# Rearranged turns of ScalarE and VectorE, and GpSimd's output scatter one turn later, in a mixture-of-experts block

**Trace summary.** The page is one execution under the profiler, slowest core; times in us unless marked ns, Lnnn a source line. Parts: engine busy times, 40 slices in busy tenths (PEclk is TensorE's granted clock), DMA queues, the critical chain, the costliest instruction groups (busy, mean ns, idle before and its releaser), DMA issues. The chain is left out here.

```text
span 1047.0 us, 22343 instructions
## 1 busy us (share of the span) xinstructions
PE 866.7 (83%) x5989; PEld 794.9 (76%) x5990; DVE 652.4 (62%) x1737; ACT 479.3 (46%) x879; POOL 422.9 (40%) x407
## 2 busy tenths in 40 slices
PE   6899996499978989988559998888888898988940
PEld 5777785378867878877559988888888898988930
DVE  5787874577857768776825555565555555555541
ACT  4665541144433443544345555554455555545420
POOL 3625201104224143143303555545555555555532
PEclk9999998589989989999869999989999999999975
DMA  8020002102112022022661222423333332334421
GB/s 287 28 81 1 1 1 97 64 1 84 46 39 84 1 84 78 6 84 84 218 213 49 79 82 82 125 77 79 79 82 80 81 76 63 71 71 82 86 46 33
DMA packets 64378, 78.51 MB, mean 75 GB/s; under 512 B 23089, under 2 KB 52746, under 8 KB 64176
## 3 DMA queue, kind: packets, MB, share of 16 engines
q0 software_dynamic: 21568, 35.20, 13.4%
q1 hardware_dynamic: 41392, 41.12, 12.6%
q10 hardware_dynamic: 1344, 1.31, 0.4%
HBM read 45.44 MB, written 41.55 MB: 83 GB/s over the span
## 5 line engine op out<-in xcount | busy, mean ns | idle before, releaser
L1668 PE MATMUL psUp<-eT,wup 128*128 128x256 f32 x1632 | 210.2, 290 | 52.7 <-issue 37.6
L1668 PEld LDWEIGHTS psUp<-eT,wup 128*128 128x128 f32 x1632 | 203.6, 197 | 59.3 <-issue 59.3
L1690 PE MATMUL psE<-wdn,gTh 128*128 128x256 f32 x1088 | 198.1, 285 | 0.0
L1690 PEld LDWEIGHTS psE<-wdn,gTh 128*128 128x128 f32 x1088 | 168.7, 192 | 0.0
L1690 PE MATMUL psE<-wdn,gTl 128*128 128x256 f32 x544 | 153.4, 282 | 0.0
L1786 DVE TENSOR_TENSOR gTl<-gu,gTh 128x512 fp32r<-128x512 f32 x136 | 93.8, 690 | 85.1 <-ACT gTh L1744 46.3
L1739 ACT ACTIVATE gu<-psUp,ubias 128x256 f32<-128x256 f32 x272 | 113.9, 470 | 61.7 <-PE psUp L1668 52.7
L1905 POOL DMA_INDIRECT shared_part<-ys,widx x68 | 71.4, 1050 | 128.8 <-ACT ys L1752 61.2
L1912 POOL DMA_INDIRECT out<-fin,oidx x68 | 110.3, 1622 | 30.8 <-issue 19.2
L1036 PE MATMUL psU<-h2T,su 128*128 128x512 f32 x384 | 107.3, 416 | 8.4 <-ACT gf L1118 7.3
L1894 POOL DMA_INDIRECT gx<-shared_part,meta x68 | 76.1, 1120 | 93.9 <-DMA shared_part<-ys,widx 64.8
(11 more groups left out here) (264 smaller groups left out, 1437.9 us busy)
## 6 DMA issues: line engine op xcount, KB each, us to landing
hin<-expert_in SPq DMA_DIRECT2D x36, 256.0 KB
X<-in_L_attn_x SPq DMA_DIRECT2D x8, 512.0 KB, 7.6
shared_part<-prow SPq DMA_DIRECT2D x8, 512.0 KB, 5.7
out<-X SPq DMA_DIRECT2D x8, 512.0 KB
shared_part<-sh SPq DMA_DIRECT2D x7, 512.0 KB
raw_up<-in_L_ffn_up_w SPq DMA_DIRECT2D x3, 1024.0 KB
raw_dn<-in_L_ffn_down_w SPq DMA_DIRECT2D x3, 1024.0 KB, 9.4
expert_in<-prow SPq DMA_DIRECT2D x8, 272.0 KB, 6.2
```

The lines of the kernel that those rows point to most:

```text
L1668: mm = nc.tensor.matmul(psU[:, c, (m % 2) * TR:(m % 2 + 1) * TR], wup[s][:, a, k, m * P:(m + 1) * P], eT[:, u, b, k], start=(n == 0), stop ...
L1690: mm = nc.tensor.matmul(psE[:, u, h * C:(h + 1) * C], (gTh, gTl)[a][:, u, m, h * P:(h + 1) * P], wdn[s][:, b, m], start=(n == 0), stop=(n ...
```

**Starting point.**

| what | value |
|---|---|
| median of 3 runs | 1057.31 us (1053.12 to 1057.32) |
| profiled execution, its own time | 1048.7 us |
| span of the profile | 1047.0 us |
| busy: PE, PEld | 866.7 us (83%), 794.9 us (76%) |
| busy: DVE, ACT, POOL | 652.4 us (62%), 479.3 us (46%), 422.9 us (40%) |
| up product psUp of the expert stage | 210.2 us busy, 1632 matmuls |
| down product psE | 198.1 + 153.4 us busy, 1632 matmuls |
| output scatter (out<-fin,oidx) | 110.3 us busy, 68 issues of 1622 ns |
| scatter of parts (shared_part<-ys,widx) | 71.4 us busy, 68 issues of 1050 ns |
| gather (gx<-shared_part,meta) | 76.1 us busy, 68 issues of 1120 ns |
| mean granted TensorE clock | 0.934 of full speed |

**Task.**

```python
h = _layernorm(x) * (1 + cb) + sb
scores = sigmoid(h @ gate_w + bias)
top_scores, top_idx = top_k(scores, 2)              # two of 8 experts for each token
top_scores = top_scores / (sum(top_scores) + 1e-6)
w = zeros((T, E)).at[arange(T)[:, None], top_idx].add(top_scores)
up = einsum('th,ehi->tei', h, up_w) + up_b          # 256 -> 1024
hact = gelu(up)
eo = einsum('tei,eih->teh', hact, down_w) + down_b  # 1024 -> 256
combined = einsum('teh,te->th', eo * 0.1, w)
shared = (gelu(h @ sw_up + sb_up) @ sw_down + sb_down) * 0.1
out = shared + combined
out = out / (max(abs(out), axis=-1) + 1e-6)
x = x + gb * out
```

**Patch.** On ScalarE and VectorE the high and low halves of tile j + 2 are written before the last of the four chunks of tile j + 1 and no longer after it. ScalarE's scaling (part_out) and VectorE's bias add (result) of a tile move from the end of its turn to the start of the next turn, behind the reads of the tables for that turn. Whether a new expert comes is read once in a turn and not twice, and the table of weight sets only where one comes. The index work (targets) comes before the second part of the new expert's weights. On GpSimd the output scatter of tile j - 1 now stands between the scatter of tile j and the gather for tile j + 1; before, the output scatter of tile j stood behind that gather. Four turns and not two are written out ahead of the loop.

```diff
@@ ...
 
     def tiles(eng, body, last=None):
 
-        body(0, 0, True, 0)
-        body(1, 1, True, 0)
-        with eng.Fori(1, FULL // 2 - 1) as i:
+        for j in range(4):
+            body(j, j % 2, True, j // 2)
+        with eng.Fori(2, FULL // 2 - 1) as i:
             body(2 * i, 0, True, i)
             body(2 * i + 1, 1, True, i)
         body(FULL - 2, 0, True, FULL // 2 - 1)
@@ ...
 
         @block.scalar
         def _(act):
-            def ahead(j, which):
-
-                e = entry(act, ntab, j, E - 1)
-                k = entry(act, ktab, j, E)
-                with act.If_ne(act.to_reg(e), 0):
+            def ahead(j, new, which):
+
+                with act.If_ne(act.to_reg(new), 0):
+                    k = entry(act, ktab, j, E)
                     slot = entry(act, stab, j, 2)
                     if later(j, 1):
                         wait(act, ey_mm, j)
@@ ...
                 act.wait_ge(ht_mm, j + 1)
                 nc.scalar.copy(eT[:, u, 0].rearrange("p k n -> p (k n)"), psH[:]).then_inc(ht_hi, 1)
 
-            def gelu(j, u):
-                e = entry(act, etab, j, E - 1)
-                if later(j, FULL) and isinstance(j, int):
-                    with needed(act, j):
-                        chunks(j, u, e)
-                else:
-                    chunks(j, u, e)
+            def chunk(j, u, e, c):
+                wait(act, eu_mm, MC * j + c + 1)
+                if later(j, 1) or c >= 2:
+                    wait(act, eu_lo, MC * j + c - 1)
+                for m in range(2):
+                    nc.scalar.activation(gu[:, c % 2, m], psU[:, c, m * TR:(m + 1) * TR], ACT.Gelu,
+                                         bias=ubias[:, bass.ds(e * MK + 2 * c + m, 1)]).then_inc(eu_g, 1)
+                act.wait_ge(eu_g, MK * j + 2 * c + 2)
+                if later(j, 2):
+                    act.wait_ge(ey_mm, j - 1)
+                nc.scalar.copy(gTh[:, u, 2 * c:2 * c + 2], gu[:, c % 2]).then_inc(eu_hi, 1)
 
             def chunks(j, u, e):
+
                 for c in range(MC):
-                    wait(act, eu_mm, MC * j + c + 1)
-                    if later(j, 1) or c >= 2:
-                        wait(act, eu_lo, MC * j + c - 1)
-                    for m in range(2):
-                        nc.scalar.activation(gu[:, c % 2, m], psU[:, c, m * TR:(m + 1) * TR], ACT.Gelu,
-                                             bias=ubias[:, bass.ds(e * MK + 2 * c + m, 1)]).then_inc(eu_g, 1)
-                    act.wait_ge(eu_g, MK * j + 2 * c + 2)
-                    if later(j, 2):
-                        act.wait_ge(ey_mm, j - 1)
-                    nc.scalar.copy(gTh[:, u, 2 * c:2 * c + 2], gu[:, c % 2]).then_inc(eu_hi, 1)
-
-            def part_out(j, u, i):
-                e = entry(act, etab, j, E - 1)
+                    if c == MC - 1:
+                        high(j + 1, 1 - u)
+                    chunk(j, u, e, c)
+
+            def part_out(j, u, i, e):
                 wait(act, ey_ev, j + 1)
                 if later(j, 2):
                     wait(act, w_st[u], 32 * i)
@@ ...
                     nc.scalar.activation(ys[:, u, h], yc[:, h], ACT.Copy, scale=meta[:, u, h, bass.ds(e + 1, 1)]
                                          ).then_inc(y_ok, 1)
 
+            def last(j):
+
+                part_out(j - 1, 1 - j % 2, (j - 1) // 2, entry(act, etab, j - 1, E - 1))
+
             def body(j, u, more, i):
-                ahead(j, (0,))
+                new = entry(act, ntab, j, E - 1)
                 if more:
-                    gelu(j + 1, 1 - u)
-                    high(j + 2, u)
-                ahead(j, (1,))
-                part_out(j, u, i)
+                    e1 = entry(act, etab, j + 1, E - 1)
+                if later(j, 1):
+                    part_out(j - 1, 1 - u, i - 1 + u, entry(act, etab, j - 1, E - 1))
+                ahead(j, new, (0,))
+                if more and isinstance(j, int) and j + 1 >= FULL:
+                    with needed(act, j + 1):
+                        chunks(j + 1, 1 - u, e1)
+                    with unneeded(act, j + 1):
+                        high(j + 2, u)
+                elif more:
+                    chunks(j + 1, 1 - u, e1)
+                ahead(j, new, (1,))
 
             high(0, 0)
-            gelu(0, 0)
-            high(1, 1)
-            tiles(act, body)
+            chunks(0, 0, entry(act, etab, 0, E - 1))
+            tiles(act, body, last)
 
         @block.vector
         def _(dve):
-            def ahead(j, which):
-                e = entry(dve, ntab, j, E - 1)
-                k = entry(dve, ktab, j, E)
-                with dve.If_ne(dve.to_reg(e), 0):
+            def ahead(j, new, which):
+
+                with dve.If_ne(dve.to_reg(new), 0):
+                    k = entry(dve, ktab, j, E)
                     slot = entry(dve, stab, j, 2)
                     for s in range(2):
                         with dve.If_eq(dve.to_reg(slot), 1 - s):
@@ ...
                 nc.vector.scalar_tensor_tensor(widx[:, u], sec[:], float(BIG), half, ALU.mult, ALU.add).then_inc(ix_ok, 1)
                 nc.vector.scalar_tensor_tensor(oidx[:, u], sec[:], -float(BIG), tok, ALU.mult, ALU.add).then_inc(ix_ok, 1)
 
-            def result(j, u, i):
-                e = entry(dve, etab, j, E - 1)
+            def result(j, u, e):
                 wait(dve, ey_mm, j + 1)
                 if later(j, 1):
                     wait(dve, y_ok, 2 * j)
                 nc.vector.tensor_tensor(yc[:], psE[:, u].rearrange("p (h c) -> p h c", c=C),
                                         dbias[:, bass.ds(e, 1), :].broadcast_to([P, 2, C]), ALU.add).then_inc(ey_ev, 1)
 
-            def total(j, u, landed):
-                e = entry(dve, etab, j, E - 1)
+            def total(j, u, landed, e):
                 wait(dve, g_in[u], landed)
                 if later(j, 1):
                     wait(dve, s_ok, 2 * j)
@@ ...
                     gated(j - 1, 1 - u)
                 if more:
                     low_g(j + 1, 1 - u, 2)
-                if more:
-                    low_g(j + 1, 1 - u, 3)
+
+            def start(j, u, i):
+                e = entry(dve, etab, j - 1, E - 1)
+                result(j - 1, 1 - u, e)
+                total(j - 1, 1 - u, 32 * i + 32 * u, e)
 
             def last(j):
 
-                u, i = j % 2, j // 2
-                total(j - 1, 1 - u, 32 * i + 32 * u)
-                end(j, u, False)
+                start(j, j % 2, j // 2)
+                end(j, j % 2, False)
 
             def body(j, u, more, i):
+                new = entry(dve, ntab, j, E - 1)
                 if later(j, 1):
-                    total(j - 1, 1 - u, 32 * i + 32 * u)
-                ahead(j, (0,))
+                    start(j, u, i)
+                ahead(j, new, (0,))
                 if more and isinstance(j, int) and j + 1 >= FULL:
                     with needed(dve, j + 1):
                         end(j, u, True)
+                        low(j + 2, u)
+                        low_g(j + 1, 1 - u, MC - 1)
                     with unneeded(dve, j + 1):
                         end(j, u, False)
+                        low(j + 2, u)
                 else:
                     end(j, u, more)
-                if more:
-                    low(j + 2, u)
-                ahead(j, (1,))
+                    if more:
+                        low(j + 2, u)
+                        low_g(j + 1, 1 - u, MC - 1)
                 targets(j, u, i)
-                result(j, u, i)
+                ahead(j, new, (1,))
 
             low(0, 0)
             for c in range(MC):
+                if c == MC - 1:
+                    low(1, 1)
                 low_g(0, 0, c)
-            low(1, 1)
             dve.wait_ge(db_in, 16)
             dve.wait_ge(io_ok, 1)
             tiles(dve, body, last)
@@ ...
                     first = bass.IndirectOffsetOnAxis(ap=widx[:, u, h:h + 1], axis=0)
                     nc.gpsimd.indirect_dma_start(out=sx_half[:, :], out_offset=first, in_=ys[:, u, h], in_offset=None,
                                                  bounds_check=2 * N - 1, oob_is_err=False).then_inc(w_st[u], 16)
+                if later(j, 1):
+                    finish(j - 1, 1 - u)
                 if not isinstance(j, int) or j + 1 < FULL:
                     gather(j + 1, 1 - u, i + u)
+                if isinstance(j, int) and j >= FULL - 2:
+                    wait(pool, w_st[u], 32 * i + 32)
+                    wait(pool, o_st[1 - u], 32 * i + 32 * u)
+
+            def finish(j, u):
                 wait(pool, f_s, 2 * j + 2)
                 for h in range(2):
                     token = bass.IndirectOffsetOnAxis(ap=oidx[:, u, h:h + 1], axis=0)
                     nc.gpsimd.indirect_dma_start(out=out[0], out_offset=token, in_=fin[:, u, h], in_offset=None,
                                                  bounds_check=N - 1, oob_is_err=False, compute_op=ALU.add).then_inc(o_st[u], 16)
```

(10 more changed lines are left out.)

**Predicted.** The prediction expected TensorE to become the limit, at 12.4 us a turn instead of 13.73 us; 28 turns save 37 us, less a few for turns with weight splits, giving 1023 us, range 1008 to 1046 us.

**Effect.** Change in run time: +2.2%.

| | before | after |
|---|---|---|
| median | 1055.17 us (1052.03 to 1057.53, 10 runs) | 1077.79 us (1073.89 to 1082.16, 9 runs) |
| ratio, 95% interval | | 1.0216 [1.0192, 1.0239] |
| span of the profiled execution | 1047.0 us | 1079.3 us |
| first to last bias add (yc) of the expert stage | 558.97 to 1019.14: 460.17 us | 566.78 to 1050.87: 484.09 us |
| mean turn, bias add of tile 10 to that of tile 31 | 13.67 us | 14.72 us |

The change made the kernel 2.2% slower. The two spans differ by more than the medians, because the profiled execution of before reached the expert stage 7.8 us earlier. From the first bias add to the last the difference is 23.9 us, against 22.6 us between the medians: the whole loss lies in the turns of the expert stage.

What follows compares the result with a forecast made beforehand.

Steps and rivals of the forecast that it cites:

- The step that failed: GpSimd's turn: output scatter, about 3.5 us, fills 1.94 us idle before the gather, delays it some 1.6 us; loop near 12 us.
- 12.4 us was predicted: Expert stage: the VectorE and ScalarE loop falls to about 11.2 us, so TensorE limits a turn at an estimated 12.4 us.
- The estimate of 37 us: Expert stage: saving over 28 turns between two up products, each falling from 13.73 to 12.4 us.
- The strongest way to the other side: GpSimd: output scatter's accumulating writes hold up the gather, loop about 14.4 us, 28 turns lose 0.7 us each; slower 0.07.

**Why the prediction was wrong.**

**What was forecast.** The prediction expected 1023 us, within 1008 to 1046 us, and gave faster a chance of 0.86. The measured time is 1077.79 us against 1055.17 us before, slower by 2.2% [1.9%, 2.4%].

**The main cause.** GpSimd now issues the output scatter of tile j - 2 only behind the scatter of tile j - 1, and VectorE's index work of tile j waits until that output scatter has landed, because it rewrites the index buffer that the scatter reads. In the profile after, this wait takes 75.8 us in 26 turns between 600 and 1000 us, and there was no such wait before. The mean turn grew from 13.67 to 14.72 us. The wait closes a loop through three engines and a DMA, and one turn of it reads, from the bias add at 871.45 us to the next at 885.83 us: 1.06 us to the scaling, 1.89 us to the issue of the scatter, 2.64 us for its two halves, 6.10 us from the issue of the output scatter until it has landed and the index work starts, 0.92 us of index work, 1.77 us of table reads and other sequencer work. The sum is 14.38 us, the length of that turn. With the output indices computed half a turn later, where the scatter has long landed, and GpSimd's order left as changed, the kernel took 1033.27 us, 27.7 us less than the kernel before on the same chip (1060.95 us), where the whole change had taken 22.6 us more than the kernel before.

**The step that failed** was the one on GpSimd. The prediction filled a 1.94 us gap of GpSimd with the output scatter, asked what this does to the gather behind it, found slack there, and concluded that this loop would stay near 12 us. It did not ask who waits for the output scatter itself, so that this wait, 2.9 us each time, and the loop that it closes, 14.38 us in the turn above, stand nowhere in its sum. It followed the gather behind the moved scatter, but not the buffer that the scatter reads: its index list, of which there are two. The profile before could not show the wait, since it ended early there: the output scatter of the tile two back was issued at 875.77 and 877.71 us, and the index work that had to wait for it started at 891.32 us, with only table reads ahead of it.

```profile
875.77 1.63 POOL L1912 DMA_INDIRECT out<-fin,oidx  x1 [0.30 <-issue]
877.71 1.59 POOL L1912 DMA_INDIRECT out<-fin,oidx  x1 [0.30 <-issue]
```

The wait stood in `targets`, whose call the diff moves. The finished rows were not what held it up: after the change the rows of one tile were done at 862.40 + 0.88 = 863.28 us, and their output scatter was issued at 877.04 us, 13.8 us later, behind the next tile's scatter.

**What held of the prediction.** The other half of the change did what was forecast. With ScalarE and VectorE rearranged and GpSimd's order put back, a turn took 12.35 us, where 12.4 us was predicted, and the kernel took 1016.23 us, 0.9593 [0.9556, 0.9631] of before. The estimate of 37 us was a little low (44.7 us were saved beside the kernel before on the same chip), in part since it counted 28 of the 33 turns; from the first bias add to the last the stage became 41.4 us shorter.

**The strongest way to the other side** came within 2 us of the measured time, 1076 us, but that is luck, since the reason was another. It had the output scatter hold up the gather until GpSimd's loop takes 14.4 us a turn. In the profile after, the sum waits only 5.8 us in all for the gather between 600 and 1000 us, and with the wait of the index work taken away GpSimd's unchanged order runs at 12.86 us a turn. The order with the late gather still takes 0.51 us a turn more than the old order; in the changed kernel that is hidden behind the longer loop.

**The parts don't add.** Alone, the new order on ScalarE and VectorE saves 44.7 us and GpSimd's costs 8.3 us (1069.26 against 1060.95 us); together they lose 22.6 us. The slowest loop sets the turn: with GpSimd's new order alone a turn took 14.00 us already, so that what the rearrangement saves in another loop no longer counts. The rearrangement also lengthens the loop through the output scatter: it moved the scaling and the bias add to the start of a turn and put the table reads between index work and bias add, where 1.76 to 2.36 us stand after the change and 0.85 us stood before. When GpSimd kept its order, 3.30 us lay between index work and bias add, more than these reads take, so that they ended no turn there; in the loop through the output scatter they are part of every turn. That they make up the step from 14.00 to 14.72 us is an inference from the traces: no run moved the reads alone.

**What to carry to other kernels.**

Before an asynchronous transfer is issued later, list every buffer that the code keeps from being rewritten until the transfer lands, its index list too, and the first instruction that rewrites each. A wait that ends early doesn't appear in a profile, so search the code for every wait on the moved transfer's semaphore and count how many turns of slack each had. An instruction placed into an idle gap on an in-order engine also takes on what the instruction ahead of it waits for: here rows that had been finished for 13.8 us stood behind a scatter that waited for the next tile.

**What the runs showed of the hardware.**

A scatter goes on after GpSimd is done with it. In the turn above GpSimd's part of the output scatter's second half ended at 881.04 us (879.45 + 1.59), and it had landed at 882.92 us, 1.9 us later, by the chain of waits after:

```profile
879.45 3.47 DMA out<-fin,oidx
...
884.17 0.30 DVEq L875
884.50 0.19 DVEq L875
884.87 0.30 DVEq L875
885.21 0.19 DVEq L875
```

The Trainium skill, DMA: Bandwidth & Descriptors, section on the anatomy of one DMA, gives a fixed cost of about 2.0 us for a DMA issued by GpSimd, most of it the receipt of the last write. The 1.9 us of the trace, in which the moving of data may have a part, are near that figure; no run here tells receipt and moving apart.

A table read on VectorE's queue, of which the last four lines show two, takes about 0.70 us from one to the next (884.17 to 884.87). The same page, section on latency and other measured facts, gives a floor of about 600 ns for a `tensor_load`; this trace is a little above it, with the register work behind the load counted in. Where the loop branch falls among the reads, the stretch from index work to bias add took 2.36 us and not 1.76 us, that is 0.6 us more.
